# Spreading v over the partitions: high and low parts in one contraction of 128 rows instead of two

## The diff under test

The tile v_parts holds, for each group g and each half of the 128 channels, 64 high parts and, on the other 64 partitions, the low parts of the same 64 channels. ScalarE writes the high parts in two activations of 64 partitions, VectorE the low parts in two subtractions that read one half of the partitions and write the other. The selection matrix for row a is the sum of those for rows a and a + 8, so that one product of 128 contraction rows adds high and low part. The rest of the kernel is as it was.

```diff
-        sel_v = sb("sel_v", [P, HD, P], F32R)
+        sel_v = sb("sel_v", [P, HD // 2, P], F32R)
...
-        v_hi = sb("v_hi", [P, NK, S], F32R)
-        v_lo = sb("v_lo", [P, NK, S], F32R)
+        v_parts = sb("v_parts", [P, NK, 2, S], F32R)
...
+        def half_rows(half):
+
+            return slice(half * (P // 2), half * (P // 2) + P // 2)
...
-                    V.tensor_copy(sel_v[:].rearrange("p a m -> p (a m)"), raw[:, 4096:6144])
+                    V.tensor_tensor(sel_v[:].rearrange("p a m -> p (a m)"), raw[:, 4096:5120], raw[:, 5120:6144], ALU.add)
...
                 for g in range(2):
                     ve.wait_ge(sem["v_f"], at(b, "v_f", g + 1))
-                    ins = V.tensor_tensor(v_lo[:, g, :], vf[:, g, :], v_hi[:, g, :].bitcast(F32), ALU.subtract)
+                    for half in range(2):
+                        high, low = half_rows(half), half_rows(1 - half)
+                        ins = V.tensor_tensor(v_parts[low, g, half, :], vf[high, g, :], v_parts[high, g, half, :].bitcast(F32), ALU.subtract)
...
                 for g in range(2):
                     sc.wait_ge(sem["proj"], at(b, "proj", g + 1))
-                    A(v_hi[:, g, :], RB[(2 + g) % 3][:], ACT.Copy)
+                    for half in range(2):
+                        A(v_parts[half_rows(half), g, half, :], RB[(2 + g) % 3][half_rows(half), :], ACT.Copy)
                     A(vf[:, g, :], RB[(2 + g) % 3][:], ACT.Copy).then_inc(sem["v_f"], 1)
...
-                    T.matmul(RB[n % 2][:], sel_v[:, j, :], v_hi[:, g, :], start=True, stop=False)
-                    T.matmul(RB[n % 2][:], sel_v[:, j, :], v_lo[:, g, :], start=False, stop=True).then_inc(sem["v_bc"], 1)
+                    half, a = divmod(j, HD // 2)
+                    T.matmul(RB[n % 2][:], sel_v[:, a, :], v_parts[:, g, half, :], start=True, stop=True).then_inc(sem["v_bc"], 1)
```

## The computation

```python
r = sigmoid(xr @ W_r.T); k = xk @ W_k.T; v = xv @ W_v.T
w = -softplus(-(xw @ W_w.T)) - 0.0001
def step(s, rkvw):                 # one token
    r_t, k_t, v_t, w_t = rkvw
    bonus = exp(u + k_t)[..., :, None] * v_t[..., None, :]
    o_t = einsum('bhi,bhij->bhj', r_t, s + bonus)
    s = exp(w_t)[..., None] * s + k_t[..., :, None] * v_t[..., None, :]
    return s, o_t
```

## The kernel as it stood

| | |
|---|---|
| Time, median of 3 (lowest to highest) | 2192.03 us (2191.49 to 2195.28) |
| Profiled execution: its own time, its span | 2189.07 us, 2187.2 us |
| TensorE matmuls | 1806.0 us busy, 83% of the span |
| TensorE weight loads (overlap the matmuls) | 1160.2 us, 53% |
| VectorE | 1533.3 us, 70% |
| ScalarE | 863.3 us, 39% |
| GpSimd | 708.0 us, 32% |

### One profiled run, no edit

The page is one execution under the profiler, slowest core; times in us unless marked ns, Lnnn a source line. Parts: engine busy times, 40 slices in busy tenths (PEclk is TensorE's granted clock), DMA queues, the critical chain, the costliest instruction groups (busy, mean ns, idle before and its releaser), DMA issues. The chain is left out here.

```text
span 2187.2 us, 30601 instructions
## 1 busy us (share of the span) xinstructions
PE 1806.0 (83%) x10670; PEld 1160.2 (53%) x10766; DVE 1533.3 (70%) x3312; ACT 863.3 (39%) x1846; POOL 708.0 (32%) x643
## 2 busy tenths in 40 slices
PE   4878998998899899889989988998666654499977
PEld 2544555465455445545545555454444443499953
DVE  2345696698669668866975896697679855577746
ACT  2343353443345333424534443343421223367733
POOL 0000141043114203401420250043038873467641
PEclk9589999999999999999999999999877665699989
DMA  4000000000000000000000000000113234676666
GB/s 143 1 1 10 1 1 10 10 1 1 20 1 1 11 10 1 1 20 0 1 10 10 1 1 20 1 1 1 39 43 105 95 124 158 200 247 201 191 218 266
DMA packets 83416, 119.13 MB, mean 54 GB/s; under 512 B 12666, under 2 KB 70078, under 8 KB 83137
## 3 DMA queue, kind: packets, MB, share of 16 engines
q1 hardware_dynamic: 67088, 79.43, 11.5%
q0 software_dynamic: 13056, 35.68, 4.4%
q10 hardware_dynamic: 3120, 2.06, 0.3%
HBM read 67.43 MB, written 51.79 MB: 55 GB/s over the span
## 5 line engine op out<-in xcount | busy, mean ns | idle before, releaser
L681 DVE TENSOR_TENSOR_SCAN s_buf<-r_work,kvb 128x512 f32<-128x512 f32 x256 | 363.5, 1422 | 0.0
L866 POOL TENSOR_TENSOR p_buf<-s_buf,r_work 128x512 f32<-128x512 f32 x128 | 152.3, 1190 | 458.4 <-DVE s_buf L681 448.6
L956 ACT ACTIVATE probs<-bank_s,nmx 128x256 f32<-128x256 f32 (+1 forms) x512 | 186.9, 452 | 94.1 <-DVE nmx L541 92.6
L866 POOL TENSOR_TENSOR r_work<-s_buf,r_work 128x512 f32<-128x512 f32 x128 | 158.1, 1237 | 171.8 <-DVE s_buf L681 171.5
L974 ACT ACTIVATE pt<-bank_s 128x1024 f32<-128x1024 f32 (+1 forms) x128 | 117.6, 918 | 226.5 <-PE bank_s L1260 226.5
L821 POOL TENSOR_TENSOR rstd<-vare,mhalf 128x4 f32<-128x4 f32 x48 | 48.4, 1008 | 482.8 <-DVE vare L475 482.8
L670 DVE TENSOR_TENSOR kvb<-r_work,bank 128x512 f32<-128x512 f32 x256 | 174.4, 681 | 12.5 <-PE bank L1383 4.4
L1958 POOL DMA_INDIRECT y_rows<-w_in_ys,m_y_idx x144 | 141.8, 985 | 83.1 <-ACT w_in_ys L2046 47.7
L541 DVE TENSOR_REDUCE nmx<-bank_s 128x4 f32<-128x1024 f32 (+1 forms) x128 | 137.6, 1075 | 41.7 <-PE bank_s L1210 40.9
L1382 PE MATMUL bank<-v_hi,sel_v 128*128 128x512 f32 x256 | 129.7, 506 | 20.0 <-DVE kvb L670 13.9
L1210 PE MATMUL bank_s<-kT,qT 32*128 32x256 f32 (+1 forms) x1024 | 138.5, 390 | 0.0
(11 more groups left out here) (405 smaller groups left out, 4173.9 us busy)
## 6 DMA issues: line engine op xcount, KB each, us to landing
m_xs<-x_rows SPq DMA_DIRECT2D x144, 144.0 KB
w_lo<-y_rows SPq DMA_DIRECT2D x4, 2048.0 KB, 22.0
w_hi<-y_rows SPq DMA_DIRECT2D x4, 2048.0 KB, 23.8
w_in_ys<-in_w SPq DMA_DIRECT2D x17, 256.0 KB, 4.0
x_new<-in_x SPq DMA_DIRECT2D x8, 512.0 KB, 4.0
x_after_rwkv<-x_b SPq DMA_DIRECT2D x8, 512.0 KB, 2.9
m_x_all<-x_after_rwkv SPq DMA_DIRECT2D x8, 512.0 KB, 4.5
out<-m_x_all SPq DMA_DIRECT2D x8, 512.0 KB, 3.5
```

What stands on the lines that cost most here:

```text
L681: V.tensor_tensor_scan(s_buf[:, n % 2, 1:S + 1], dec[:, n // HD, :], kvb[:, n % 2, :], 0.0, ALU.mult, ALU.add).then_inc(sem["state"], 1)
L866: G.tensor_tensor(p_slot(n), s_buf[:, n % 2, 0:S], rf[:, n // HD, :], ALU.mult).then_inc(sem["rs"], 1)
L956: ins = A(probs[:, n % 2, x, h * w:h * w + w], score_banks[n % 2][:, x, h * w:h * w + w], ACT.Exp, bias=nmx[:, n, 2 * x + h:2 * x + h + 1])
```

## Forecast, written ahead of the run

The prediction took VectorE as the full engine in the scans, 11.74 of 12 us. Its terms, 8 + 3 - 4, gave a gain of about 7 us, hence 2185 us, with a range from 2168 to 2200 us.

## Timing with the edit

Slower: a run takes 0.65% more time than it did.

The changed kernel takes 2207.68 us (median of 7 runs, 2196.81 to 2209.73), the kernel before 2190.37 us in the same comparison (7 runs, 2181.23 to 2195.28). The ratio is 1.0065, 95% interval 1.0040 to 1.0091: slower by 14 us by the ratio, by 17 us between the medians.

The account below looks back on a forecast made before the run.

Parts of the forecast that it names:

- Time freed on TensorE is mostly off the path: In the 32 scans: some 64 to 84 us freed on TensorE, little of it on the path, as VectorE is full.
- The gain of 8 us in the scans: Scans of 8 batches: VectorE regains half of about 16 us idle time, 8 us, including 4.4 us waiting for the spread.
- 3 us more in the last batch: Last batch, woven with expert rows at a lower clock: a product costs more there, so 3 us are added.
- The waits that the prediction halved: VectorE's idle time over some 90 us of scans in each of 8 batches, about 16 us, half counted as gain.
- ScalarE's added activation: Ahead of TensorE's next projection: two activations instead of one of 0.60 us, about 0.5 us per batch on its path.
- the 4 us predicted for it: Cost over all batches of ScalarE's high part becoming two activations, on TensorE's path: 4 us in all.
- VectorE's added subtractions: Second subtractions on VectorE, claimed to fall where it has slack; no cost counted.
- The way to the other side: TensorE, less busy in the scans, gets a lower clock, above all among expert rows; slower by over 0.2%: chance 0.20.
- the 2203 us named for it: Kernel's end with a lower TensorE clock and ScalarE's and VectorE's extra operations fully on the path: 2203 us.

## Looking back

### Why the prediction was wrong

The main cause: without the second product of each spread, TensorE is granted the lower clock, 1.2 GHz, for about three times as long among the scans (92 us against 31 us over seven batches, in one profiled execution of each kernel). There it becomes the engine that VectorE waits for, and the kernel takes 2207.68 us instead of 2190.37, where 2185 was predicted. Sending the product a second time in the changed kernel, with no use for its result, brought the time back to 0.9997 (0.9976 to 1.0018) of the kernel before; leaving the product of the low parts out of the kernel before, with nothing else changed, made it 1.0146 (1.0099 to 1.0194). That the clock is what costs the time is seen with the same instructions: with the product sent twice, the first 16 scans took 53.71 us in a batch at 2.4 GHz throughout and 57.25 us in one with 10 us at 1.2 GHz. That it is TensorE's load which brings the clock back sooner is the likeliest reading and not shown apart from the timing of its products.

- Time freed on TensorE is mostly off the path, because VectorE is full in the scans: right. At the full clock, 16 scans take 42.06 us with one product per spread and 42.10 with two.
- The gain of 8 us in the scans, from VectorE's waits for TensorE, and 3 us more in the last batch: this is the step that failed. It took the waits of the kernel before, at the clock of the kernel before, and assumed that they could only shrink. They grew: the multiplication's wait for the spread from 4.4 to 5.7 us over the kernel, and in the first 16 scans of one batch all waits for TensorE's results from 1.3 to 4.6 us. In place of a gain, the scans of the first seven batches took 12.3 us longer. Nor did the gain come where the clock was full: in the second 16 scans of a batch VectorE waited 3.4 us for TensorE before and 3.2 us after, as only the 0.2 us for the spread went and the waits for attention's results and for the group's sum stayed. The waits that the prediction halved were mostly not for the spread. For the 3 us of the last batch the prediction had no row; its two halves of the scans were 1.2 us shorter (168.25 against 169.47 us).
- ScalarE's added activation costs about 0.5 us a batch on TensorE's path: right in mechanism, 0.7 us in size. The gap ahead of the second projection grew from 0.83 to 1.55 us, as the timeline after shows:

```profile
799.81 1.19 ACT L1033 ACTIVATE v_parts<-bank 64x512 fp32r<-64x512 f32 x2 [2.48 <-DVE r_work L646]
...
801.01 0.60 ACT L1034 ACTIVATE r_work<-bank 128x512 f32<-128x512 f32 x1
...
801.72 0.30 PEld L1121 LDWEIGHTS bank<-r_work,wrk 128*128 128x128 f32 x2 [1.55 <-issue]
```

  An activation of 64 partitions takes as long as one of 128, 0.60 us. It was not visible in the time: with these operations kept and two products per spread, the kernel took 0.9997 of before. The interval of 0.2% on either side, 4 us, is as wide as the 4 us predicted for it over the kernel.
- VectorE's added subtractions fall where it has slack: nothing contradicts it, and that same run bounds them together with ScalarE's.
- The way to the other side was named, a lower granted clock, and was given no price of its own: slower by over 0.2% had a chance of 0.20, and the 2203 us named for it needed ScalarE's and VectorE's added operations fully on the path too. It was placed above all among the expert rows of the last batch. It came in the middle batches, among the scans, where the clock before was already dipping in every batch (0.97 or 0.94 in the first 16 scans). That dip was the warning: the filler products in the source and a clock that falls for 3 to 7 us in each batch were reasons to expect that work taken from TensorE there is paid back in clock.

The Trainium skill, "TensorE: Matmul & The Clock Gate", section "What's actually happening", says that the throttled state is the default and that activity releases it. The runs agree: the kernel with a useless product is as fast as before, and the one with less work is slower. The Trainium skill, same page, section "Terms", estimates the penalty as the throttled time times one half for a clock of 4 out of 8. By that estimate, 61 us more of low clock would cost 31 us; measured, the scans of seven batches grew by 12.3 us, and the measurement decides. An estimate from the runs comes to the same size: 61 us at the 0.35 us that each us of low clock cost the first 16 scans (57.25 less 53.71 us, over 10 us) is 21 us, less the 1.3 us that the saved product was worth there at the lower clock (57.25 against 55.96 us), 9 us over seven batches, leaves 12 us.

### What to carry to other kernels

Before taking work from TensorE, look at the granted clock in the stretch: where it dips in every batch and another engine sets the pace, the work removed can be worth almost nothing, and its removal can cost clock. Run the changed kernel once with an equal useless product in the place of the one removed: it separates what the rest of the change costs from what the missing product costs in clock. Price a gain from "waits for TensorE" only after asking at which clock those waits were recorded.

### What the runs showed of the hardware

- In the first 16 scans the clock fell with no pause of TensorE over 1.14 us ahead of it. In all seven batches profiled, before the change and after, it fell during or within 1.7 us after 32 products of 64 rows and 16 columns that TensorE's records show as 3.74 us of busy time without a pause. A pause of 2.00 us before the same scans cost no time where two products per spread followed. The busy share by the records does not tell which clock is granted: it was 93% in a stretch at full clock (49.97 of 53.71 us) and 95% in the same stretch with 10 us at 1.2 GHz (54.29 of 57.25 us).
- The low time varied from batch to batch of one kernel, though the instructions are the same: in the changed kernel from 10 to 20 us in the scans of a batch, with the product sent twice from 0 to 10. With it sent twice in the first 16 scans alone, it was 3 us in those of three batches and 10 to 14 us in those of four.
- With the same instructions, each us at 1.2 GHz lengthened the first 16 scans by about 0.35 us (57.25 less 53.71, over some 10 us). VectorE was busy 11.74 of 12 us in the scans at the full clock, so not all of TensorE's delay reached the time.
- Still open: what decides how soon the clock rises again, and why it falls earlier in the kernel before with its low product left out than in the changed kernel, with the same number of spread products (7 us into the first 16 scans in five of seven batches, against 12 to 14 us).
